# Moving four small pieces of a pass to other slots: gate activation, next batch's norms, query sum, a down product

## The chip, the core and the metric

The kernel runs on one core of one Trainium2 chip. The metric is device time in microseconds for one execution. TensorE is called PE here, VectorE DVE, ScalarE ACT, GpSimd POOL and SyncE SP, as in the profile. PE's clock has two levels, 2.4 and 1.2 GHz; the profile gives the granted clock as a share of the full one.

## What is computed

For 16 batches of 512 tokens of width 128, in float32:

```python
xn = layernorm(x)
s  = retention(xn)        # 16 heads, rotary q and k, decay mask, group norm per head, silu gate, output product
f  = ffn(xn):             # h = rmsnorm(xn); softmax attention with 16 heads; X = xn + ctx @ wo
                          # h2 = rmsnorm(X); router picks 2 of 8 experts; every expert and a shared one:
                          # silu(h2 @ gate) * (h2 @ up) @ down, weighted by the router, summed onto X
out = x + s * silu(f)
```

The 8 experts and the shared one are computed in full for all tokens, in 18 units of 128 hidden columns.

## The kernel before

Each engine has its own instruction stream, written out by hand as a function `iteration(i, A, Bs, C, last)`, called a pass here. Pass i works on three batches at once: the front part (A: norms, projections, retention, attention maxima and half of the attention) of batch i, the middle part (Bs: rest of the attention, residual, router, first expert units) of batch i-1, and the tail (C: last expert units, final sum) of batch i-2. There are 18 passes, 0 to 17; passes 2 to 14 have all three parts and a batch ahead.

A pass is cut into `K = 20` slots, the loop `for s in range(K)` that each engine runs with `if` lines that place a step in a slot. Where no step stands between, the order of the lines is the order in the engine's queue. Engines meet through semaphores that count steps. PSUM has eight banks, and `bank_free`, `bank_full` and `bank_read` wait for a bank's turn.

What a slot holds on PE, in order (lines 800 to 865): first half of the attention scores; first half of the maximum scores (slots 1 to 15); the expert unit's gate product; special steps; the down product of an earlier unit; second half of the scores; second half of the maximum scores and one head's retention scores; the unit's up product; special steps; the value product (`att_pv`, psum<-arena,vt) and the retention sums (`ret_sums`, psum<-rsc,vr). The scores have one pair of banks, so their second half waits until ACT has read the first half with its exps (L1309). `GAPS = (8, 16)` are the slots with no expert unit. A unit goes gate product on PE, tanh on ACT (L1382), gate's product on DVE (`gate`, L1106), up product on PE, up's product on DVE (`up`, L1112), weight on POOL (`weight`, L1595, a slot later), down product on PE two slots after the gate. Gate and up products share bank 6, so up waits for DVE's read of the gate.

DVE's steps in a slot: first row maximum (`row_max`, L1008), gate's product, second row maximum, mask of the retention scores (`ret_mask`, L969), up's product, then special ones. In slots 3, 7, 11 and 15 `maxima` (L1015 to L1018) follows the up's product.

The steps that the change moves:

- `next_input` does not exist before; its two transfers stand at the start of SP's pass (lines 478 to 483): the spill of `xn` of batch i, and the load of the next batch's `x_in`.
- `norm_stats(i + 1)` on DVE in slot 4 (L913, L916): mean and variance of the next batch. `norms(i + 1)` on POOL in slot 4 (L1492 to L1508): ten small operations on `lnc`, two of them powers. ACT's normalisations of that batch stand in slots 5 and 6 (L1246, L1253).
- `norm2` on DVE in slot 6 (L1055): four products of the residual with the RMS factor, which POOL's `norm2` (L1559 to L1563) makes in slot 5; on DVE it stands ahead of the unit's `gate`. PE's `h2_transposed` in slot 6 waits for it.
- `gate_silu` on DVE in slot 5 (L980): the retention gate's activation from ACT's tanh; POOL's first `scale` in slot 11 waits for it.
- `scale(i, 2)` on POOL in slot 17 (L1547 power, L1550, L1554): the group norm's third group of heads. `query_sum` (L1520) stands in slot 18, and ACT's `query_high` (L1277) at the end of slot 18 waits for it. `key_low` (L1526) and `query_low` (L1531) follow on POOL.
- the down product of the unit of slot 15 stands on PE in slot 17; slot 18 has none.

Of the kernel before, what the change touches and what calls it, by code (L numbers as in the profile page):

```python
# [32 lines left out]
B, S, D = 16, 512, 128  # L33
NT = S // P
# [17 lines left out]
CS = 9  # L52
GAPS = (8, 16)
# [54 lines left out]
def unit_at(s):  # L108

    s %= K  # L110
    if s in GAPS:
        return -1
    return [t for t in [*range(CS, K), *range(CS)] if t not in GAPS].index(s)
# [72 lines left out]
def build(nc, ins, tabs, out):  # L186
    with ExitStack() as ctx:
# [45 lines left out]
        x_in = sb("x_in", [P, NT, D])  # L233
# [3 lines left out]
        xn, hn = sb("xn", [P, NT, D]), sb("hn", [P, NT, D])  # L237
# [144 lines left out]
        flat = "p i n -> p (i n)"  # L382
# [4 lines left out]
        def _(sp):  # L387
# [4 lines left out]
            def x_tiles(b):  # L392
                return ins["x"][bass.ds(b, 1)].rearrange("o (i p) d -> p (o i) d", p=P)
# [40 lines left out]
            def spill_rotary(b):  # L434
# [5 lines left out]
                for k, (parts, dst) in enumerate((parts_k, parts_q)):  # L440
                    sp.wait_ge(*rlo_done.count(b, k + 1))
                    for n, part in enumerate(parts):
                        sp.dma_start(dst[:, n, :, :], rot[:, part, :]).then_inc(spilled_r.sem, 16)

            def slot_rotary(b, g):

                if g >= 2:
                    sp.wait_ge(*bank_full(f"rs{(g - 2) * HG + HG - 1}", b))
                elif b:
                    sp.wait_ge(*bank_full(f"rs{(g + 2) * HG + HG - 1}", b - 1))  # L450
                for src, dst in ((d_rq, rqp), (d_rk, rkp)):
                    for m in range(HG):
                        sp.dma_start(dst[SLOT * m:SLOT * m + ROWS, g % 2, :].bitcast(F32),
                                     src[g * HG + m].rearrange("k d s -> (k d) s")).then_inc(slot_r[g].sem, 16)
# [10 lines left out]
            def iteration(i, A, Bs, C, last=False):  # L465
                b, c = i - 1, i - 2
                ahead = A and not last
                tiles = "o p (i d) -> p (o i) d"
                if A:
                    xn_to = d_xn[bass.ds(i, 1)].rearrange("o p n -> p (o n)")  # L470
                    x_next = None if last else x_tiles(i + 1)
                if Bs:
                    s_to = d_s[bass.ds(b, 1)].rearrange("o p n -> p (o n)")
                    xn_from = d_xn[bass.ds(b, 1)].rearrange(tiles, d=D)
                if C:
                    s_from, x_again = d_s[bass.ds(c, 1)].rearrange(tiles, d=D), x_tiles(c)
                    out_to = out[bass.ds(c, 1)].rearrange("o (i p) d -> p (o i) d", p=P)
                if A:
                    sp.wait_ge(*xn_done.count(i, NT))
                    sp.dma_start(xn_to, xn[:].rearrange(flat)).then_inc(xn_spilled.sem, 16)  # L480
                    if not last:
                        sp.wait_ge(*hn_done.count(i, NT))
                        sp.dma_start(x_in[:], x_next).then_inc(x_ld.sem, 16)
                if A:
                    if Bs:
                        sp.wait_ge(*bank_full("sc11_1", b))
                    slot_group(i, 2)
                if Bs:
                    sp.wait_ge(*xn_spilled.count(b, 16))
                    sp.dma_start(xn_b[:], xn_from).then_inc(xn_b_ld.sem, 16)  # L490
                if C:
                    sp.wait_ge(*Yv.before(c))
                    sp.dma_start(x_res[:], x_again).then_inc(x_res_ld.sem, 16)
                    sp.wait_ge(*s_spilled.count(c, 16))
                    sp.dma_start(s_res[:], s_from).then_inc(s_res_ld.sem, 16)
                if A:
                    if Bs:
                        sp.wait_ge(*bank_full("sc15_1", i))
                    slot_group(i, 3)
                    slot_maxima(i, 0)  # L500
                if Bs:
                    sp.wait_ge(*bank_read("sp", i))
                    sp.dma_start(s_to, s_out[:].rearrange(flat)).then_inc(s_spilled.sem, 16)
                if A:
                    slot_rotary(i, 2)
                    slot_maxima(i, 1)
                if Bs:
                    sp.wait_ge(*bank_read("wT", i))
                    if C:
                        for k in range(WB):  # L510
                            sp.wait_ge(*w_bcast[k].count(c, w_bcast[k].per))
                    sp.dma_start(d_w, wTs).then_inc(w_spilled.sem, 16)
                if A:
                    slot_rotary(i, 3)
                    slot_maxima(i, 2)
                if C:
                    sp.wait_ge(*Yv.count(c, 3))
                    sp.dma_start(out_to, Y[:]).then_inc(stored.sem, 16)
                if ahead:
                    spill_qk(i + 1)  # L520
                if A:
                    slot_maxima(i, 3)
                if ahead:
                    sp.wait_ge(*bank_full("sc3_1", i))
                    sp.wait_ge(*spilled_a.count(i + 1, 96))
                    slot_group(i + 1, 0)
                    sp.wait_ge(*bank_full("sc7_1", i))
                    slot_group(i + 1, 1)
                    spill_rotary(i + 1)
                    sp.wait_ge(*spilled_r.count(i + 1, 96))  # L530
                    slot_rotary(i + 1, 0)
                    slot_rotary(i + 1, 1)

            spill_qk(0, first=True)
            sp.wait_ge(spilled_a.sem, 96)
            slot_group(0, 0)
# [10 lines left out]
        def _(pe):  # L547
# [236 lines left out]
            def iteration(i, A, Bs, C, last=False):  # L784
# [5 lines left out]
                for s in range(K):  # L790
# [2 lines left out]
                    m, of = (s + H - NT, b) if early else (s - LAG, i)  # L793
                    unit, units = unit_at(s), (b if s >= CS else c)
                    has_unit = (Bs if s >= CS else C) and unit >= 0
                    last_unit, of_last = unit_at(s - 2), (b if s - 2 >= CS else c)
                    has_down = (Bs if s - 2 >= CS else C) and last_unit >= 0
                    if s == LAG and A:
                        pe.wait_ge(*bank_read("av", i))
# [84 lines left out]
        def _(v):  # L884
# [241 lines left out]
            def iteration(i, A, Bs, C, last=False):  # L1126
                b, c = i - 1, i - 2
                ahead = A and not last
                for s in range(K):
# [11 lines left out]
                        context(i, i, 0)  # L1141
                    if A and s == 16:
                        context(i, i, 1)
                    if Bs and s == 6:
                        norm2(i)
                    if Bs and s == 7:
                        split_h2(i)
                        retention_out(i)
                    if has_unit:
                        gate(units, unit)  # L1150
                    if Bs and s == 5:
                        residual(i, C)
                    if Bs and s == 8:
# [32 lines left out]
                        states(i, 2)  # L1186
                    if A and s == 3:
                        gates(i, 1)
                    if A and s == 5:
                        gate_silu(i)  # L1190
                    if ahead and s == 4:
                        norm_stats(i + 1)
                    if Bs and s == 9:
                        router_weights(b)
                    if C and s == 10:
# [286 lines left out]
        def _(p):  # L1482
# [114 lines left out]
            def iteration(i, A, Bs, C, last=False):  # L1597
                b, c = i - 1, i - 2
                ahead = A and not last
                for s in range(K):  # L1600
# [8 lines left out]
                        key_low(i + 1)  # L1609
                    if ahead and s == 19:  # L1610
                        query_low(i + 1)
                    if ahead and s == 4:
                        norms(i + 1)
                    if A and s in (8, 12, 16):
                        square(i, s // NT - 2)
                    if Bs and s == 0:
# [6 lines left out]
                        norm2(b)  # L1623
                    if Bs and s == 9:
                        combine(b)
                    if A and s in (11, 13, 17):
                        scale(i, {11: 0, 13: 1, 17: 2}[s])
                    if Bs and s == 1:
                        scale(b, G - 1)

# [54 lines left out]
```

## Time and profile before

| | us |
|---|---|
| median of 3 runs (2128.28 to 2134.56) | 2133.79 |
| the profiled execution, its own time | 2130.51 |
| its span, first to last instruction | 2128.2 |
| PE busy | 1989.2 |
| DVE busy | 1598.8 |
| ACT busy | 1008.4 |
| POOL busy | 876.2 |

A slot is read off PE's stream: it begins with the first scores (psum<-aqp,akp) or, in slots 4 to 7, with the first maximum scores (psum<-akp,aqp). Pass 4 begins at 514.98 and ends at 640.43; its slots 5 to 8 begin at 546.37, 552.52, 559.68 and 568.16, its slots 17 to 19 at 621.41, 628.66 and 633.86. The number in square brackets on a timeline row is the idle time ahead of the instruction, with what ended it.

### The profile page before, as it was taken

The numbers are of one execution on the slowest core, as the hardware profiler recorded it, in microseconds if no ns is written. First come the engines' busy times: TensorE is split into PE (matmuls) and PEld (weight loads), VectorE is DVE, ScalarE is ACT, GpSimd is POOL, SyncE is SP. The second block draws the span as 40 slices with busy tenths as digits, with TensorE's granted clock in tenths as the row PEclk, the third lists the DMA queues.
The fourth block names the chain that finished last, engine by engine and source line by source line (L and its number), as shares of the span: only waits on it lengthen the run. The fifth ranks groups of instructions, "written<-read, shape, count | busy, mean of one in ns | idle before, by whom it ended". The sixth has DMA issues, their size and how long they took to land.

```text
span 2128.2 us, 36652 instructions
## 1 busy us (share of the span) xinstructions
PE 1989.2 (93%) x13408; PEld 1105.8 (52%) x13408; DVE 1598.8 (75%) x2802; ACT 1008.4 (47%) x1623; POOL 876.2 (41%) x872
## 2 busy tenths in 40 slices
PE   5888999999999999999999999999999999999987
PEld 2435455554555555455555545555465555545544
DVE  6657688786968878697786868878687886868745
ACT  2344545444454545445454544545444454544532
POOL 3232433534354443434434353353425434343434
PEclk7688999999999999999999999999999999999999
DMA  7031322414123141312314132231412314132101
GB/s 226 26 106 38 99 83 64 121 34 137 41 86 106 44 141 38 119 60 79 105 43 149 37 102 77 67 117 37 142 32 79 105 43 149 37 110 65 51 24 60
DMA packets 127043, 174.52 MB, mean 82 GB/s; under 512 B 21521, under 2 KB 50961, under 8 KB 126865
## 3 DMA queue, kind: packets, MB, share of 16 engines
q1 hardware_dynamic: 106848, 137.23, 21.2%
q10 hardware_dynamic: 20016, 34.95, 5.4%
q8 instruction: 108, 1.77, 0.3%
q14 instruction: 71, 0.57, 0.1%
HBM read 107.87 MB, written 64.23 MB: 81 GB/s over the span
## 4 chain that ended last, share of the span: by engine, by line
PE 72%; POOL 9%; DVE 8%; issue 5%; ACT 4%; DMA 1%; DVEq 1%; SPq 0%; ACTq 0%; POOLq 0%
PE psum L551 67%; PE psum L557 3%; ACT arena L1309 2%; DVE hid L1106 2%; POOL hid L1595 2%; PE psum L713 2%; DVE mx L1008 2%; POOL gn L1547 1%; DVE xn_b L1055 1%; ACT hid L1382 1%; DVE rsc L969 1%; POOL lnc L1494 1%; POOL lnc L1502 1%; POOL rs L1563 1%; POOL rs L1561 1%
## 5 line engine op out<-in xcount | busy, mean ns | idle before, releaser
L1309 ACT ACTIVATE arena<-psum 128x1024 f32<-128x1024 f32 x512 | 525.0, 1025 | 437.3 <-PE psum L551 432.9
L1008 DVE TENSOR_REDUCE mx<-psum 128x2 f32<-128x1024 f32 x512 | 624.8, 1221 | 111.0 <-PE psum L551 107.1
L1595 POOL TENSOR_TENSOR hid<-hid,wbc 128x512 f32<-128x512 f32 x256 | 335.4, 1313 | 349.5 <-DVE hid L1112 326.7
L1106 DVE SCALAR_TENSOR_TENSOR hid<-hid,psum 128x512 f32<-128x512 f32 x288 | 197.1, 684 | 200.7 <-ACT hid L1382 200.6
L1547 POOL TENSOR_TENSOR gn<-gn,neghalf 128x16 f32<-128x16 f32 x64 | 186.2, 2909 | 363.7 <-DVE gn L993 363.7
L551 PE MATMUL psum<-hid,w_down 128*128 128x512 f32 x576 | 298.6, 600 | 2.8 <-POOL hid L1595 2.4
L551 PE MATMUL psum<-arena,vt 128*26 128x512 f32 x2048 | 284.4, 628 | 17.2 <-ACT arena L1309 17.0
L551 PE MATMUL psum<-aqp,akp 26*128 26x512 f32 x1024 | 260.9, 505 | 22.6 <-ACT arena L1309 22.0
L551 PE MATMUL psum<-akp,aqp 24*128 24x512 f32 x1024 | 267.8, 513 | 8.6 <-DMA akp<-d_ak 8.6
L551 PEld LDWEIGHTS psum<-aqp,akp 26*128 26x128 f32 x1024 | 96.2, 185 | 284.0 <-issue 163.3
L1112 DVE TENSOR_TENSOR hid<-hid,psum 128x512 f32<-128x512 f32 x288 | 195.8, 680 | 31.1 <-PE psum L551 30.7
L1382 ACT ACTIVATE hid<-psum 128x512 f32<-128x512 f32 x288 | 170.6, 592 | 77.4 <-PE psum L551 75.3
L969 DVE TENSOR_TENSOR rsc<-psum,causal 128x512 f32<-128x512 f32 x256 | 174.9, 683 | 34.6 <-PE psum L551 34.5
L551 PE MATMUL psum<-h_hi,w_up_hi 128*128 128x512 f32 x288 | 149.6, 519 | 31.8 <-DVE hid L1106 30.3
L551 PEld LDWEIGHTS psum<-rqp,rkp 24*128 24x128 f32 x1024 | 149.5, 191 | 19.1 <-issue 8.3
L551 PE MATMUL psum<-rqp,rkp 24*128 24x128 f32 x1024 | 153.5, 270 | 2.5 <-ACT Us L1331 1.6
L551 PE MATMUL psum<-h_hi,w_gate_hi 128*128 128x512 f32 x288 | 144.2, 501 | 1.5 <-DVE hid L1112 1.5
L551 PEld LDWEIGHTS psum<-akp,aqp 24*128 24x128 f32 x1024 | 99.4, 188 | 85.9 <-issue 71.4
L551 PEld LDWEIGHTS psum<-rsc,vr 128*17 128x17 f32 x2048 | 53.6, 100 | 169.7 <-DVE rsc L969 112.0
L551 PE MATMUL psum<-rsc,vr 128*17 128x128 f32 x2048 | 109.3, 286 | 20.1 <-DVE rsc L969 20.1
L1299 ACT CAST rows_T<-psum 8x512 fp32r<-8x512 f32 x64 | 36.9, 576 | 179.4 <-PE psum L557 179.4
L551 PEld LDWEIGHTS psum<-hid,w_down 128*128 128x128 f32 x576 | 101.0, 191 | 35.3 <-issue 16.8
(181 smaller groups left out, 3049.3 us busy)
## 6 DMA issues: line engine op xcount, KB each, us to landing
wbc<-d_w ACTq DMA_DIRECT2D x128, 256.0 KB, 3.3
aqp<-d_aq SPq DMA_DIRECT2D x256, 48.0 KB
akp<-d_ak SPq DMA_DIRECT2D x256, 48.0 KB
d_rk<-rot SPq DMA_DIRECT2D x48, 256.0 KB, 3.2
d_rq<-rot SPq DMA_DIRECT2D x48, 256.0 KB, 3.5
rqp<-d_rq SPq DMA_DIRECT2D x256, 48.0 KB
rkp<-d_rk SPq DMA_DIRECT2D x256, 48.0 KB
d_aq<-aq_hi SPq DMA_DIRECT2D x32, 256.0 KB, 3.0
```

Of the source, the lines that this page charges most:

```text
L551: return pe.matmul(o, l, r, start=start, stop=stop, **kw)
L557: ins_ = pe.transpose(bankof(use, t)[0:rows, i * P:(i + 1) * P], src(i), ident[:])
L713: ins_ = pe.transpose(bankof(use)[:, k * P:(k + 1) * P], Os[:, k * P:(k + 1) * P], ident[:])
L969: v.tensor_tensor(rsc[:, h % 2, :].rearrange(cs, c=NT), bankof(use).rearrange(cs, c=NT), causal[:].unsqueeze(1).to_broadcast([P, NT, P]), ...
L1008: v.tensor_reduce(mx[:, i, h:h + 2], pair(use, b), AX_X, ALU.max).then_inc(*read(use, b))
L1106: v.scalar_tensor_tensor(t, t, 1.0, bankof(f"ga{u}", b), ALU.add, ALU.mult).then_inc(*read(f"ga{u}", b))
L1112: v.tensor_tensor(t, t, bankof(f"up{u}", b), ALU.mult).then_inc(*read(f"up{u}", b))
L1299: a.copy(mTs, bankof(f"mT{g}")[0:2 * HG, :]).then_inc(*read(f"mT{g}"))
L1309: a.activation(PT[:, k:k + 2, :], pair(use), ACT.Exp).then_inc(*read(use))
L1382: a.activation(hid[:, u % 3, :], bankof(f"ga{u}", b), ACT.Tanh, scale=0.5).then_inc(th2.sem, 1)
L1547: p.tensor_tensor(factor, var, neghalf[:, 0:NT * HG].rearrange("p (c m) -> p c m", c=NT), ALU.pow).then_inc(gnp.sem, 1)
L1595: p.tensor_tensor(t, t, wbc[:, e % WB, :], ALU.mult).then_inc(hidw.sem, 1)
```

## The change

The load of x and the spill of xn become a function `next_input`, called once ahead of the first batch and then in each pass, for the batch after, behind the spill of the retention output. The norm statistics and POOL's norms of batch i+2 are made in slots 14 and 15 of pass i (batch 1's stay in slot 4 of pass 0). On DVE `norm2` goes behind the unit's gate product in slot 6, and `gate_silu` from slot 5 to the end of slot 7. On POOL `scale(i, 2)` goes from slot 17 to the end of slot 19, behind `query_sum`. On PE the down product of slot 15's unit goes from slot 17 to slot 18.

```diff
@@ SP
+            def next_input(b):
+                sp.wait_ge(*xn_done.count(b, NT))
+                sp.dma_start(d_xn[bass.ds(b, 1)].rearrange("o p n -> p (o n)"), xn[:].rearrange(flat)).then_inc(xn_spilled.sem, 16)
+                if b < B - 1:
+                    sp.wait_ge(*hn_done.count(b, NT))
+                    sp.dma_start(x_in[:], x_tiles(b + 1)).then_inc(x_ld.sem, 16)
...
-                if A:
-                    sp.wait_ge(*xn_done.count(i, NT))
-                    sp.dma_start(xn_to, xn[:].rearrange(flat)).then_inc(xn_spilled.sem, 16)
-                    if not last:
-                        sp.wait_ge(*hn_done.count(i, NT))
-                        sp.dma_start(x_in[:], x_next).then_inc(x_ld.sem, 16)
...
                     sp.dma_start(s_to, s_out[:].rearrange(flat)).then_inc(s_spilled.sem, 16)
+                if ahead:
+                    next_input(i + 1)
                 if A:
                     slot_rotary(i, 2)
...
+            next_input(0)
             spill_qk(0, first=True)
@@ PE
-                    last_unit, of_last = unit_at(s - 2), (b if s - 2 >= CS else c)
+                    made = {GAPS[1] + 1: GAPS[1], GAPS[1] + 2: GAPS[1] - 1}.get(s, s - 2)
+                    last_unit, of_last = unit_at(made), (b if made >= CS else c)
@@ DVE
-                    if Bs and s == 6:
-                        norm2(i)
...
                     if has_unit:
                         gate(units, unit)
+                    if Bs and s == 6:
+                        norm2(i)
...
-                    if A and s == 5:
+                    if A and s == 7:
                         gate_silu(i)
-                    if ahead and s == 4:
-                        norm_stats(i + 1)
+                    if i == 0 and s == 4:
+                        norm_stats(1)
+                    if A and i + 2 < B and s == 14:
+                        norm_stats(i + 2)
@@ POOL
-                    if ahead and s == 4:
-                        norms(i + 1)
+                    if i == 0 and s == 4:
+                        norms(1)
+                    if A and i + 2 < B and s == 15:
+                        norms(i + 2)
...
-                    if A and s in (11, 13, 17):
-                        scale(i, {11: 0, 13: 1, 17: 2}[s])
+                    if A and s in (11, 13, 19):
+                        scale(i, {11: 0, 13: 1, 19: 2}[s])
```

## Rows read from the trace of the kernel before

**Rows 1.** The page, busy us, share of the span and instructions of each engine

```profile
PE 1989.2 (93%) x13408; PEld 1105.8 (52%) x13408; DVE 1598.8 (75%) x2802; ACT 1008.4 (47%) x1623; POOL 876.2 (41%) x872
```

**Rows 2.** Windows: passes 2 to 14, pass 4; length, engines' busy, clock, DMA share, GB/s

```profile
262.46:1905.33 1642.87, 1577.42 (x10897) 880.94 (x10894) 1293.75 (x2262) 810.78 (x1313) 703.15 (x703) 0.99 0.28 83
514.98:640.43 125.45, 119.99 (x842) 67.21 (x839) 99.50 (x174) 62.41 (x101) 54.10 (x55) 1.00 0.28 83
```

**Rows 3.** Windows, slots 6, 8, 17, 18 and 19 of pass 4

```profile
552.52:559.68 7.16, 5.69 (x46) 3.79 (x43) 7.09 (x10) 3.84 (x8) 3.39 (x4) 1.00 0.00 1
...
568.16:573.71 5.55, 4.73 (x45) 2.51 (x45) 4.38 (x15) 2.63 (x5) 0.61 (x1) 1.00 0.03 8
...
621.41:628.66 7.25, 7.25 (x48) 3.91 (x47) 4.42 (x9) 3.54 (x5) 0.67 (x2) 1.00 0.45 145
628.66:633.86 5.20, 4.59 (x39) 2.46 (x36) 2.13 (x4) 2.54 (x3) 4.98 (x4) 1.00 0.35 106
633.86:640.43 6.57, 5.48 (x42) 2.84 (x39) 1.98 (x3) 3.06 (x4) 5.65 (x6) 1.00 0.52 148
```

**Rows 4.** Windows, slots 6, 8 and 19 of pass 15, the last with a batch

```profile
1942.91:1948.95 6.04, 5.63 (x47) 3.79 (x44) 6.01 (x10) 1.94 (x3) 2.25 (x2) 1.00 0.02 4
1957.41:1964.33 6.92, 6.35 (x46) 3.31 (x46) 4.39 (x15) 2.63 (x5) 0.61 (x1) 0.75 0.02 5
2019.79:2025.12 5.33, 5.33 (x43) 2.85 (x40) 2.07 (x3) 2.54 (x3) 2.36 (x3) 1.00 0.16 49
```

**Rows 5.** Timeline of POOL, slots 17 to 19 of pass 4

```profile
628.29 2.91 POOL L1547 TENSOR_TENSOR gn<-gn,neghalf 128x16 f32<-128x16 f32 x1 [6.58 <-DVE gn L993]
...
633.99 1.28 POOL L1520 TENSOR_TENSOR qd<-rot 128x512 f32<-128x512 f32 x1
```

**Rows 6.** Timeline of ACT, slot 19 of pass 4

```profile
635.30 0.62 ACT L1277 CAST rot<-qd 128x512 fp32r<-128x512 f32 x1 [3.39 <-POOL qd L1520]
```

**Rows 7.** Timeline of DVE, slots 5 and 6 of pass 4

```profile
552.42 1.25 DVE L980 SCALAR_TENSOR_TENSOR gin<-rot,gin 128x1024 f32<-128x1024 f32 x1
...
554.85 1.88 DVE L1055 TENSOR_SCALAR xn_b<-X,rs 128x128 f32<-128x128 f32 x4
```

**Rows 8.** Timeline of POOL, slots 5 and 6 of pass 4

```profile
547.13 0.20 POOL L1492 TENSOR_TENSOR lnc<-mv,consts 128x4 f32<-128x4 f32 x1 [7.14 <-DVE mv L916]
...
551.17 1.27 POOL L1595 TENSOR_TENSOR hid<-hid,wbc 128x512 f32<-128x512 f32 x1
...
553.81 1.01 POOL L1563 TENSOR_TENSOR rs<-rs,neghalf 128x4 f32<-128x4 f32 x1
554.79 1.28 POOL L1595 TENSOR_TENSOR hid<-hid,wbc 128x512 f32<-128x512 f32 x1
```

**Rows 9.** Timeline of DVE, slot 6 of pass 15

```profile
1945.07 0.86 DVE L1055 TENSOR_SCALAR xn_b<-X,rs 128x128 f32<-128x128 f32 x4
```

**Rows 10.** Timeline of PE, slot 17 of pass 4

```profile
624.36 1.02 PE L551 MATMUL psum<-hid,w_down 128*128 128x512 f32 x2
625.31 0.50 PE L551 MATMUL psum<-aqp,akp 26*128 26x512 f32 x2
```

**Rows 11.** Timeline of DVE, slots 7 and 8 of pass 4

```profile
567.90 0.16 DVE L1018 SCALAR_TENSOR_TENSOR m<-mx,m_hi 128x16 f32<-128x16 f32 x1
568.74 1.23 DVE L1008 TENSOR_REDUCE mx<-psum 128x2 f32<-128x1024 f32 x1 [0.67 <-PE psum L551]
```

**Rows 12.** Timeline of ACT, slot 8 of pass 4

```profile
570.32 0.23 ACT L1349 ACTIVATE lg<-lg 128x32 f32<-128x32 f32 x1 [0.25 <-DVE lg L1072]
```

**Rows 13.** Timeline of DVE, slots 4 and 5 of pass 4

```profile
545.74 0.87 DVE L913 BATCH_NORM_STATS2 stats<-x_in 128x6 f32<-128x128 f32 x4
546.67 0.38 DVE L916 BATCH_NORM_AGGREGATE mv<-stats 128x2 f32<-128x6 f32 x4
```

**Rows 14.** Timeline of DVE, slot 15 of pass 4

```profile
607.95 1.23 DVE L1008 TENSOR_REDUCE mx<-psum 128x2 f32<-128x1024 f32 x1 [0.73 <-PE psum L551]
```

**Rows 15.** Windows, part of the start, 21 to 24 us

```profile
21.00:24.00 3.00, 2.78 (x9) 1.02 (x8) 2.15 (x3) 0.43 (x1) 1.27 (x1) 1.00 1.08 395
```

More of the change, by code:

```diff
@@ L468, in iteration @@
                 tiles = "o p (i d) -> p (o i) d"
-                if A:
-                    xn_to = d_xn[bass.ds(i, 1)].rearrange("o p n -> p (o n)")
-                    x_next = None if last else x_tiles(i + 1)
                 if Bs:
@@ L477, in iteration @@
                     out_to = out[bass.ds(c, 1)].rearrange("o (i p) d -> p (o i) d", p=P)
-                if A:
-                    sp.wait_ge(*xn_done.count(i, NT))
-                    sp.dma_start(xn_to, xn[:].rearrange(flat)).then_inc(xn_spilled.sem, 16)
-                    if not last:
-                        sp.wait_ge(*hn_done.count(i, NT))
-                        sp.dma_start(x_in[:], x_next).then_inc(x_ld.sem, 16)
                 if A:
```

## The prediction

> **What bounds the kernel now.** I read the busy shares first, then cut the steady passes into slots with the windows view, then read the timeline of the slots that are longer than their matmuls explain. PE is busy for 93% of the span, DVE for 75% [rows 1]. Passes 2 to 14 take 1642.87 us, 126.4 each; pass 4, at the full clock, takes 125.45, of which PE is busy 119.99 [rows 2]. So PE's instruction stream is the bound, and only three things can be won: the 5.5 us a pass in which PE visibly waits, the smaller pauses inside its busy time, and the stretches at the low clock. 13 x 125.45 = 1630.9, so low clock costs 1642.87 - 1630.9 = 12.0 us over these passes (mean clock 0.99).
>
> Where PE waits in pass 4: slot 6 lasts 7.16 us with 5.69 of PE, slot 8 5.55 with 4.73, slots 18 and 19 5.20 and 6.57 with 4.59 and 5.48; slot 17 has none, 7.25 of 7.25 [rows 3]. These are the slots that the change touches.
>
> **Slots 17 to 19: query sum and down product.** In slot 17 POOL starts the power of the third group's scaling at 628.29; it lasts 2.91, two multiplies and a weight multiply follow, and the query sum starts only at 633.99 and ends at 635.27 [rows 5]. ScalarE's high part of the query, which stands at the end of slot 18 in its queue, waits 3.39 us for that sum [rows 6], and behind it stand the exps of slot 19: that is PE's gap in slot 19. With the scaling moved to slot 19, POOL meets in slot 18 only a weight multiply (about 1.3) ahead of the sum; its inputs are rotated in slot 17. So the sum is done some 5 us earlier, before ScalarE has finished slot 18's exps, and the wait is gone. What is late next: nothing on ScalarE; the scaling (2.91 and two multiplies, some 4.3 us) now runs from late in slot 19 into the next pass, where a weight multiply queues behind it, but that one's down product stands only in slot 1, a slot of some 5 to 7 us later.
>
> The down product of slot 15's unit leaves slot 17: there PE goes from it to the next scores in 625.31 - 624.36 = 0.95 us [rows 10], with no wait, so slot 17 becomes 7.25 - 0.95 = 6.30. In slot 18 it stands between gate and second scores, just where PE waits for exps and then for the gate's product on DVE. Slot 19 of pass 15 has the same products, one down among them, and no query work behind it: 5.33 us [rows 4]. I take that for slots 18 and 19. Sum: 19.02 before (7.25 + 5.20 + 6.57), 6.30 + 5.33 + 5.33 = 16.96 after, 2.06 less; the passes 1 to 14 have it: **-28.8 us**. Bounds: nothing of slot 19's 6.57 - 5.33 = 1.24 is won (a rival, below), or all.
>
> **Slot 6: norm statistics a batch ahead, norm products behind the gate's.** DVE's norm products start at 554.85, when POOL's power for them ends (553.81 + 1.01) [rows 7, 8]. POOL is late since the next batch's ten norm operations (from 547.13) and the weight multiply behind them (551.17) stand ahead [rows 8]. Then the four products take 1.88, though the same four take 0.86 in pass 15 [rows 7, 9]: they meet POOL's weight multiply of 554.79, 1.28 long [rows 8]. The gate's product waits behind, and with it the up product on PE. Pass 15 has no next batch, so no norm operations: its slot 6 lasts 6.04 us [rows 4]. With the norms gone the factors are ready before the gate's tanh, and POOL is through with the weight by then. Putting the products behind the gate's lets up go at once, but the second row maximum, then the mask, end at the same time, since that maximum waits for its scores on PE: so I count 6.04 and nothing more. 7.16 - 6.04 = 1.12; passes 1 to 14: **-15.7 us**. In pass 1 it may be more, as slots 0 to 8 have no experts there. Leaving slot 4 also takes 1.3 us of statistics from DVE [rows 13], for which I count nothing: slot 5 waits for masks that follow PE's scores.
>
> Here the Trainium skill can be weighed (SBUF — State Buffer, Who interferes with whom): a DVE operation in a two-port mode, tensor_scalar among them, and a GpSimd operation lock each other out for a whole instruction. The trace agrees, 1.88 against 0.86.
>
> **Slot 8: gate activation.** The activation lasts 1.25 on DVE [rows 7]. From slot 5 it pushed back only slot 6's first row maximum, and DVE's end of slot 6 was set by the norm products. In slot 7 it comes behind the negated maxima, whose last operation ends at 567.90 + 0.16 = 568.06; the first row maximum of slot 8 waited 0.67 for PE until 568.74 [rows 11]. So that maximum starts at 569.31, 0.57 late. Behind it on DVE stands the router's shift, ScalarE's router exponential waits 0.25 for it already [rows 12], and the second exps stand behind that; PE's value product waits for them. So slot 8 takes the 0.57 in full: passes 2 to 15, **+8.0 us**. Bounds: 0 if PE's pause covers it, and 1.25.
>
> **Slot 14: norm statistics and POOL's norms.** On DVE the statistics last from 545.74 to 547.05, 1.31 us [rows 13]. At the end of slot 14 they have 0.73 of idle time ahead of the first row maximum of slot 15 [rows 14], which so comes 1.31 - 0.73 = 0.58 late. What of that reaches PE no row tells: nothing, if PE's down product, which stands between that maximum's scores and the next ones, and DVE's wait for the tanh take it; all, otherwise. DVE has more such pauses in slot 15, so I take 0.1 a pass, for 13 passes **+1.3 us**. The far bound: no row shows the statistics beside POOL multiplies. If one of them waits as the first norm product did (1.88 - 0.86 = 1.02), it is 13 x 1.02 = 13 us. I stay near the low end, as their own row (0.87 for four) is nearest.
>
> By the same section of the Trainium skill, a DVE instruction with one SBUF input outside the two-port modes never contends with GpSimd; by it the price stays at 0.1; with L1055's row it would be 1.02. No row here shows the statistics beside POOL work.
>
> On POOL the ten operations, 551.17 - 547.13 = 4.0 us [rows 8], go into slots 15 and 16; the weight multiply of slot 15's unit falls behind them by some 2.3 us, but its down product is now in slot 18. SyncE's queue: the spill of xn and the load of x, with their waits on ScalarE's norms of slots 5 and 6, move from the pass's start to slot 7, ahead of the third group's rotary loads, which PE wants in slot 12. Nothing.
>
> **Start.** For batch 0 these two transfers now stand ahead of the six spills that PE's first scores wait for. DMA is full there (share 1.08, 395 GB/s [rows 15]): 2 x 262 KB / 395 GB/s = 1.3 us, **+1.3**. Bounds 0.8 (the two issues) and 3.
>
> **Clock.** The low stretches in these passes come in slots 18, 19 and 6, where PE paused. With most pauses gone I count two thirds of 12.0: **-8 us**. Bounds 0 and 12.
>
> **Sum**: -28.8 - 15.7 + 8.0 + 1.3 + 1.3 - 8.0 = -41.9, made against the profiled execution (2130.51, its span 2128.2): 2130.51 - 41.9 = **2089 us**. The median of the runs, 2133.79, lies 3.3 above that execution; as low clock differs from run to run and most of it should go, I leave the 3.3 out.
>
> **Rivals.**
> - *The low clock moves to slot 8.* The activation widens PE's pause there to about 1 us, after the router's tiny products. Pass 15's slot 8 shows it: clock 0.75, 6.92 us against 5.55 [rows 3, 4]. 1.37 x 14 = 19 more: 2108. If it lasts twice as long and the 8 us are not won either, 38 + 8 more: 2135, no change. Against it: most slots 8 now stay at 1.00 with a pause of 0.8 (5.55 - 4.73).
> - *The change doesn't do what it says in slot 19*: the query sum still comes late, behind the weight multiply. 1.24 x 14 = 17 and the 8 us of clock: 2114. Against: the sum has 5 us to spare.
> - *One of the statistics waits for POOL*, 1.02 in each of 13 passes: 2102. Against it speaks the even length of the four in slot 4.
> - *The activation is hidden*, as PE's own pause of 0.8 in slot 8 takes it: 2081. Against: that pause is the wait for the very exps that it delays.
> - *Slower*: the four statistics each wait for a POOL operation, 4 x 1.02 = 4.1 us in slot 14, on a DVE that paces slot 15: 13 x 4.1 = 53, 2142. It decides from 41.9 / 13 = 3.2 us a pass. Against: POOL has only two or three operations there.
>
> **How the numbers follow.** Forecast 0.53; low clock in slot 8 0.13 (2108) and 0.05 (2135); slot 19 unchanged 0.10; one statistics wait 0.08; activation hidden 0.07; slower 0.04. The range takes all but the long form and the slower one: from 2081 less the last 4 us of low clock and some 4 of pass 1, 2073, to 2114. 0.3%, about what a measurement of this kernel can tell, is 6.4 us: faster 0.91, same 0.05, slower 0.04.
>
> **What would show it.** Right: in a pass at the full clock, slot 17 6.3, slots 18 and 19 5.3, slot 6 6.0, slot 8 6.1, slot 15 longer by no more than 0.2; no wait of the query's high part for the query sum; norm products in 0.9. Wrong: a wait of ScalarE in slot 19, a statistics group longer than 1.4, a clock below 1.00 in most slots 8.

## The result and the profile after

The changed kernel takes 2082.06 us (median, 2075.85 to 2084.75), beside 2134.18 of the kernel before on the same chip: a ratio of 0.9751, 95% interval 0.9715 to 0.9787. Forecast were 2089, worked out as 41.9 us less than the profiled execution of the kernel before (2130.51). The medians differ by 52, and the profiled execution of the changed kernel took 2075.85 us, 54.7 less; its span is 2073.5. It is the fastest of four.

From the page of the changed kernel, the busy shares and the chain that ended last by engine (they answer to [rows 1]):

```profile
PE 1969.4 (95%) x13408; PEld 1097.2 (53%) x13408; DVE 1583.9 (76%) x2802; ACT 1004.7 (48%) x1623; POOL 861.8 (42%) x872
...
PE 79%; DVE 10%; issue 5%; ACT 4%; DMA 1%; POOL 1%; SPq 0%; POOLq 0%; ACTq 0%; DVEq 0%
```

PE executes the same 13408 matmuls and is the bound as before; POOL has 1% of the chain. The windows view of the changed kernel: 24 to 28 us of the start, pass 1 and its slots 6 and 7, passes 2 to 14, pass 5 (wholly at the full clock) and its slots 6 and 8, then slots 9, 17, 18 and 19 of pass 4. The columns are those of [rows 2].

```profile
24.00:28.00 4.00, 0.14 (x2) 0.00 (x0) 3.54 (x5) 2.64 (x3) 3.72 (x3) 0.73 1.07 398
...
147.91:258.15 110.24, 102.96 (x769) 56.29 (x766) 84.84 (x156) 56.51 (x90) 37.89 (x42) 0.97 0.27 77
175.35:179.22 3.87, 3.34 (x39) 2.44 (x36) 3.84 (x8) 3.87 (x12) 1.41 (x3) 1.00 0.00 0
179.22:186.20 6.98, 6.09 (x61) 5.18 (x58) 6.29 (x10) 2.27 (x4) 0.00 (x0) 1.00 0.41 126
258.15:1854.10 1595.95, 1562.08 (x10897) 875.77 (x10894) 1276.30 (x2254) 806.94 (x1313) 688.30 (x693) 1.00 0.29 86
626.39:749.08 122.69, 120.12 (x842) 67.37 (x839) 98.19 (x174) 62.04 (x101) 53.07 (x55) 1.00 0.28 85
663.93:669.98 6.05, 5.64 (x46) 3.81 (x43) 5.12 (x9) 3.52 (x8) 1.42 (x2) 1.00 0.00 0
678.46:684.24 5.78, 5.09 (x46) 2.59 (x46) 5.25 (x15) 2.52 (x5) 0.61 (x1) 1.00 0.12 35
...
561.40:566.85 5.45, 5.45 (x43) 2.96 (x42) 5.35 (x18) 3.56 (x6) 0.00 (x0) 1.00 0.04 9
...
609.15:615.56 6.41, 6.41 (x45) 3.54 (x45) 4.23 (x8) 3.54 (x5) 1.29 (x2) 1.00 0.50 148
615.56:620.89 5.33, 5.33 (x41) 2.83 (x38) 3.00 (x5) 3.04 (x4) 3.31 (x4) 1.00 0.46 120
620.89:626.39 5.50, 5.41 (x41) 2.84 (x38) 2.07 (x3) 2.54 (x3) 5.42 (x4) 1.00 0.89 283
```

A steady pass, one at the full clock from end to end, went from 125.45 [rows 2] to 122.69: slots 17 to 19 from 19.02 to 17.07 (6.41 + 5.33 + 5.33; slot 19 is 5.50 in pass 4 alone), slot 6 from 7.16 to 6.05, slot 8 from 5.55 to 5.78 and slot 9 from 5.39 to 5.45. That is 1.95 + 1.11 - 0.23 - 0.06 = 2.77 of the 2.76. The windows of the kernel before for pass 1 and its slots 6 and 7, which stand in no group above:

```profile
145.00:262.46 117.46, 105.94 (x769) 58.25 (x766) 85.02 (x156) 56.41 (x90) 40.45 (x44) 0.94 0.25 77
172.62:179.42 6.80, 4.21 (x38) 2.88 (x35) 5.38 (x9) 4.38 (x11) 3.49 (x8) 0.78 0.00 0
179.42:188.15 8.73, 7.84 (x63) 6.74 (x60) 4.64 (x8) 1.76 (x3) 0.00 (x0) 0.78 0.21 66
```

The whole span, stretch by stretch, after less before: start +1.62 (34.43 for 32.81), pass 0 +1.29 (113.48 for 112.19), pass 1 -7.22, passes 2 to 14 -46.92, pass 15 +0.3 (120.11 for 119.79), what follows it -3.8 (99.29 for 103.08). The sum is -54.7, the difference of the spans 2128.2 and 2073.5. Of passes 2 to 14, 13 x 2.76 = 35.9 is the steady pass and the other 11.0 is low clock: 12.0 before, 1595.95 - 13 x 122.69 = 1.0 after.

The timelines of the changed kernel, first DVE in slots 6, 7, 8 and 14 of pass 4, then ACT in slots 8 and 18, then POOL in slots 5, 14, 18 and 19:

```profile
543.76 0.87 DVE L1058 TENSOR_SCALAR xn_b<-X,rs 128x128 f32<-128x128 f32 x4
544.71 1.23 DVE L1011 TENSOR_REDUCE mx<-psum 128x2 f32<-128x1024 f32 x1
...
555.45 1.21 DVE L983 SCALAR_TENSOR_TENSOR gin<-rot,gin 128x1024 f32<-128x1024 f32 x1
556.59 1.21 DVE L1011 TENSOR_REDUCE mx<-psum 128x2 f32<-128x1024 f32 x1
...
594.90 0.87 DVE L916 BATCH_NORM_STATS2 stats<-x_in 128x6 f32<-128x128 f32 x4
...
558.15 0.23 ACT L1354 ACTIVATE lg<-lg 128x32 f32<-128x32 f32 x1 [0.62 <-DVE lg L1075]
...
619.21 0.61 ACT L1282 CAST rot<-qd 128x512 fp32r<-128x512 f32 x1
...
540.26 1.01 POOL L1568 TENSOR_TENSOR rs<-rs,neghalf 128x4 f32<-128x4 f32 x1
...
594.78 1.28 POOL L1600 TENSOR_TENSOR hid<-hid,wbc 128x512 f32<-128x512 f32 x1
...
615.81 1.28 POOL L1525 TENSOR_TENSOR qd<-rot 128x512 f32<-128x512 f32 x1
...
622.81 2.90 POOL L1552 TENSOR_TENSOR gn<-gn,neghalf 128x16 f32<-128x16 f32 x1
```

Compared with [rows 5, 6], the query sum starts at 615.81, 0.25 into slot 18, where it started 0.13 into slot 19 before; the high part of the query at 619.21 has no wait, where it waited 3.39. The power of 2.90 comes behind both. Compared with [rows 7, 8], the power for the norm products is done at 540.26 + 1.01 = 541.27, 0.17 into slot 6, where it was done 2.30 into it; the four products take 0.87 for 1.88, and the second row maximum of the slot starts 3.61 after the slot for 4.73 (552.52 to 557.25). Compared with [rows 11, 12], the first row maximum of slot 8 starts 0.97 into the slot for 0.58, and the router exponential has waited 0.62 for 0.25.

### The profile page after: what moved, and what is told of

It is laid out like the page before. It is cut to its first block, busy times and chain, and to the rows that moved or that the text cites. A ratio compares the mean times of both kernels' runs of the same rounds, so it can differ in the third digit from the quotient of the medians.

```text
span 2073.5 us, 36652 instructions
## 1 busy us (share of the span) xinstructions
PE 1969.4 (95%) x13408; PEld 1097.2 (53%) x13408; DVE 1583.9 (76%) x2802; ACT 1004.7 (48%) x1623; POOL 861.8 (42%) x872
## 4 chain that ended last, share of the span: by engine, by line
PE 79%; DVE 10%; issue 5%; ACT 4%; DMA 1%; POOL 1%; SPq 0%; POOLq 0%; ACTq 0%; DVEq 0%
PE psum L553 74%; PE psum L559 4%; DVE mx L1011 3%; ACT arena L1314 2%; DVE rsc L972 2%; DVE hid L1109 2%; PE psum L715 2%; DVE m L1020 1%; DVE gin L983 1%; ACT hid L1387 1%; DVE hid L1115 1%; DVE s_out L1003 1%; POOL hid L1600 0%; ACT Os L1318 0%; DMA sin_k<-tab_sin_k 0%
## 5 line engine op out<-in xcount | busy, mean ns | idle before, releaser
L1011 DVE TENSOR_REDUCE mx<-psum 128x2 f32<-128x1024 f32 x512 | 625.0, 1221 | 113.6 <-PE psum L553 108.4
L553 PE MATMUL psum<-arena,vt 128*26 128x512 f32 x2048 | 278.8, 617 | 16.3 <-ACT arena L1314 16.3
```

Source lines behind the costliest of these rows:

```text
L553: return pe.matmul(o, l, r, start=start, stop=stop, **kw)
L1011: v.tensor_reduce(mx[:, i, h:h + 2], pair(use, b), AX_X, ALU.max).then_inc(*read(use, b))
```

## The experiments

All edits are against the changed kernel unless it says otherwise; "a pass" is a steady one at the full clock. The ratios are to the kernel before.

**The scaling back in slot 17**, ahead of the query sum.

```diff
-                    if A and s in (11, 13, 19):
-                        scale(i, {11: 0, 13: 1, 19: 2}[s])
+                    if A and s in (11, 13, 17):
+                        scale(i, {11: 0, 13: 1, 17: 2}[s])
```

> The changed kernel with one edit undone: the third group's scaling stands on POOL in slot 17 again, ahead of the query sum. Theory (the query sum's lateness holds up ScalarE's exps of slot 19): in a pass at the full clock slot 19 goes from 5.33 back to about 6.6 us, ScalarE's high part of the query waits over 2 us for the sum again, slots 17 and 18 stay at 6.4 and 5.3; 14 passes x 1.2 = 17 us, and some low clock comes back in slots 18 and 19: 2097 to 2110 us. Rival (the move of the down product did it, and the query's order matters little): 2082 us, slot 19 at 5.3.

Measured: 2111.57 us, 0.9879 (0.9847 to 0.9911), just above the range of the theory. Its windows for passes 2 to 14 and for slots 18 and 19 of pass 6, then ACT's and POOL's timeline there:

```profile
266.90:1884.41 1617.51, 1570.95 (x10897) 878.28 (x10894) 1265.21 (x2254) 807.42 (x1313) 688.94 (x693) 1.00 0.29 85
...
877.17:882.50 5.33, 5.33 (x41) 2.84 (x38) 2.25 (x4) 2.54 (x3) 5.11 (x4) 1.00 0.46 122
882.50:888.96 6.46, 5.48 (x43) 2.84 (x40) 1.97 (x3) 3.05 (x4) 5.57 (x6) 1.00 0.51 165
```

```profile
883.83 0.62 ACT L1282 CAST rot<-qd 128x512 fp32r<-128x512 f32 x1 [2.90 <-POOL qd L1525]
...
876.83 2.91 POOL L1552 TENSOR_TENSOR gn<-gn,neghalf 128x16 f32<-128x16 f32 x1 [5.74 <-DVE gn L996]
...
882.51 1.29 POOL L1525 TENSOR_TENSOR qd<-rot 128x512 f32<-128x512 f32 x1
```

The wait of the query's high part is back (2.90) and slot 19 with it (6.46), while slots 17 (6.39) and 18 stay as in the changed kernel. Passes 2 to 14 are 21.6 longer than in the changed kernel: 13 x 1.13 = 14.7 is slot 19 itself, the rest is mostly low clock, in slot 19 of passes 3, 5, 7, 9 and 14 (7.4 to 7.6 there) and in the slot that follows it.

**The same edit alone**, made to the kernel before: the scaling in slot 19, all else as it was.

> The kernel before with one edit: the third group's scaling on POOL moved from slot 17 to slot 19, behind the query sum. Theory: slot 19 from 6.57 to 5.33, slots 17 and 18 as before (7.25, 5.2), 14 x 1.24 = 17 us, and most of the low clock in slots 18 and 19 goes as well, some 8 us: 2106 to 2112 us. Rival (the low clock comes from slot 18's two pauses without a down product, not from slot 19's): the low clock stays, 2117 us.

Measured: 2116.42, 0.9924 (0.9898 to 0.9950). Windows of passes 2 to 14, and of slots 18 and 19 of pass 6:

```profile
261.17:1886.45 1625.28, 1568.53 (x10898) 878.63 (x10896) 1303.37 (x2262) 809.36 (x1313) 702.27 (x703) 0.99 0.29 84
...
875.08:880.29 5.21, 4.61 (x39) 2.45 (x36) 2.89 (x5) 3.04 (x4) 3.30 (x4) 1.00 0.50 123
880.29:885.62 5.33, 5.33 (x41) 2.84 (x38) 2.07 (x3) 2.54 (x3) 5.25 (x4) 1.00 0.85 266
```

Slot 19 is 5.33 and a steady pass 124.22 (pass 8), so 13 x 1.23 = 16.0 of the 17.6 that passes 2 to 14 lose. The low clock stays, in slots 6 and 18, where PE still pauses (1625.28 - 13 x 124.22 = 10.4 of the 12.0): the rival was nearer on that point.

**The down product back in slot 17.**

```diff
-                    made = {GAPS[1] + 1: GAPS[1], GAPS[1] + 2: GAPS[1] - 1}.get(s, s - 2)
-                    last_unit, of_last = unit_at(made), (b if made >= CS else c)
+                    last_unit, of_last = unit_at(s - 2), (b if s - 2 >= CS else c)
```

> The changed kernel with one edit undone: the down product of slot 15's unit stands in slot 17 again. Theory (in slot 18 it fills pauses of PE, in slot 17 it only adds 0.95 us): slot 17 goes from 6.40 to about 7.3, slot 18 from 5.33 only to about 5.1, as PE waits there for exps and for the gate's product again; 0.7 us a pass, 14 passes: about 2092 us, perhaps some low clock more. Rival (PE's work is the same sum wherever it stands): slot 17 longer and slot 18 shorter by the same 0.9, 2082 us.

Measured: 2096.06, 0.9819 (0.9802 to 0.9837). Windows of passes 2 to 14 and of slots 17 and 18 of pass 6:

```profile
261.89:1873.83 1611.94, 1570.05 (x10899) 877.30 (x10896) 1277.31 (x2254) 806.42 (x1313) 688.15 (x693) 1.00 0.29 85
...
863.03:870.28 7.25, 7.25 (x47) 3.92 (x46) 4.42 (x8) 3.53 (x5) 1.29 (x2) 1.00 0.50 140
870.28:875.50 5.22, 4.62 (x40) 2.47 (x38) 2.89 (x5) 3.04 (x4) 3.32 (x4) 1.00 0.40 115
```

Slot 17 takes the product back in full (+0.84) and slot 18 gets only 0.11 shorter: the pause of 0.6 in slot 18 was the cover. A steady pass takes 123.44. The pause costs a second time: slot 18 is partly at the low clock in passes 4, 7, 10 and 12 (6.7 to 6.8), and 1611.94 - 13 x 123.44 = 7.2 is lost to it.

**The gate activation back in slot 5.**

```diff
-                    if A and s == 7:
+                    if A and s == 5:
                         gate_silu(i)
```

> The changed kernel with one edit undone: the gate activation stands in slot 5 again. Theory (in slot 7 it delays slot 8's first row maximum and so the router's exponential and the second exps; in slot 5 it is covered once the norms are gone): slot 8 back from 5.78 to 5.55, slot 9 from 5.46 to 5.39, slot 6 stays at 6.05; 14 x 0.3 = 4 us less, 2078 us. Rival (with the norm products behind the gate's, the activation in slot 5 pushes slot 6's row maximum, gate and products back): slot 6 longer by 0.3 or more, 2082 us or slower.

Measured: 2079.05 (2074.35 to 2083.68), 0.9749 (0.9724 to 0.9775). A pass takes 122.35, slot 8 is back at 5.55 and slot 9 at 5.38, and slot 6 stays at 6.05. Passes 2 to 14 take 1591.76 in place of 1595.95: the 4 us stand in the trace, the medians alone would not carry them.

**Three edits, one slot.** Norms a batch ahead, the activation's move, and the order of the norm products all reach slot 6. I undid them singly, in pairs, and left each alone; the other edits stay. First the order undone (norm products ahead of the gate's product again):

```diff
+                    if Bs and s == 6:
+                        norm2(i)
                     if has_unit:
                         gate(units, unit)
-                    if Bs and s == 6:
-                        norm2(i)
```

> The changed kernel with one edit undone: the norm products stand ahead of the gate's product in slot 6 again. Theory (slot 6 was won by taking the norms off POOL; the order of the two on DVE is worth nothing, since the second row maximum waits for PE's scores): slot 6 stays at 6.05, 2082 us. Rival (the order was what let the up product start): slot 6 longer by 0.5 to 1.1 us, 2089 to 2097 us.

Measured: 2085.02, 0.9760 (0.9733 to 0.9788); slot 6 6.05, a pass 122.69 as in the changed kernel. What follows pass 15 takes 102.39 for 99.29 (more on that below). Then the norms undone:

```diff
-                    if i == 0 and s == 4:
-                        norm_stats(1)
-                    if A and i + 2 < B and s == 14:
-                        norm_stats(i + 2)
+                    if ahead and s == 4:
+                        norm_stats(i + 1)
...
-                    if i == 0 and s == 4:
-                        norms(1)
-                    if A and i + 2 < B and s == 15:
-                        norms(i + 2)
+                    if ahead and s == 4:
+                        norms(i + 1)
```

> The changed kernel with the norms undone: norm statistics on DVE and the ten norm operations on POOL stand in slot 4 for the next batch again; the norm products stay behind the gate's, the activation in slot 7. Theory 1 (the norms on POOL ahead of the RMS factors are what made slot 6 long): slot 6 from 6.05 back to about 7, 2095 us. Theory 2 (two edits cover the same wait: behind the gate's product, and with the activation out of slot 5, the norm products come late enough for POOL to be done): slot 6 about 6.1, 2083 us.

Measured: 2088.94, 0.9791 (0.9760 to 0.9821). Slot 6 is still 6.05 and a pass 122.70: in the steady pass the norms are not missed. What is longer lies mostly in the first two passes: pass 0 takes 117.08 for 113.48, at a clock of 0.59 for 0.65, and pass 1 116.08 for 110.24, at 0.91 for 0.97. These two passes differ from execution to execution (below), so this is not shown to come from the norms. Then both of these diffs together, so that the activation alone is moved:

> The changed kernel with the norms in slot 4 again and the norm products ahead of the gate's again; the activation stays in slot 7. Theory 1 (norms alone): the same as with the norms undone, slot 6 about 7, 2095 us. Theory 2 (either edit does it): only now slot 6 is long, 6.6 to 7.1 us, since the first norm product waits for POOL's weight multiply and the gate's product behind it: 2090 to 2095 us.

Measured: 2086.90, 0.9791 (0.9763 to 0.9820), slot 6 at 6.30: both expectations missed. Then the order alone (the diffs of norms and activation undone) and the norms alone (those of order and activation undone):

> Of the three edits that touch slot 6 this keeps one: norm products behind the gate's product. The norm statistics and norms are back in slot 4 of the pass before, the gate activation is back in slot 5. Query sum and down product as in the changed kernel. Theory 1 (POOL's factor chain, late by the ten norm operations and by the operation that the activation holds up, decides slot 6, and the order of DVE alone does not help, since the second row maximum waits for the norm products in either order): slot 6 stays at 6.9 to 7.2, slot 8 5.55, a pass 123.3 to 123.5, 2092 to 2100. Theory 2 (any one of the three edits is enough): slot 6 at 6.05 to 6.3, a pass 122.4 to 122.6, 2081 to 2088.

> Of the three edits that touch slot 6 this keeps one: norm statistics and norms a batch ahead. Gate activation back in slot 5, norm products ahead of the gate's product again. Theory of the prediction (the norms on POOL are what makes the factors late; without them slot 6 goes as in the last pass of the kernel before): slot 6 at 6.04, slot 8 5.55, a pass 122.4, 2079 to 2086. Rival (the activation is the cause, by the POOL operation that it holds up): slot 6 stays at 6.6 to 7.1, a pass 123.0 to 123.5, 2088 to 2095.

Measured: order alone 2090.32, 0.9798 (0.9777 to 0.9819); norms alone 2081.41, 0.9759 (0.9739 to 0.9779). The norms alone do what the prediction's theory said; the order alone falls between its two theories, with slot 6 at 6.56. Slot 6 of pass 5, and what DVE and POOL do there, first with the order alone:

```profile
671.73:678.29 6.56, 5.63 (x45) 3.80 (x42) 6.54 (x10) 3.85 (x8) 3.39 (x4) 1.00 0.00 0
```

```profile
671.63 1.26 DVE L983 SCALAR_TENSOR_TENSOR gin<-rot,gin 128x1024 f32<-128x1024 f32 x1
...
674.54 1.41 DVE L1058 TENSOR_SCALAR xn_b<-X,rs 128x128 f32<-128x128 f32 x4
675.87 1.21 DVE L1011 TENSOR_REDUCE mx<-psum 128x2 f32<-128x1024 f32 x1
...
671.89 1.05 POOL L1564 TENSOR_TENSOR rs<-rs,consts 128x4 f32<-128x4 f32 x1
673.02 1.01 POOL L1566 TENSOR_TENSOR rs<-rs,neghalf 128x4 f32<-128x4 f32 x1
```

with the activation's move alone:

```profile
666.92:673.22 6.30, 5.71 (x47) 3.80 (x44) 5.73 (x9) 3.84 (x8) 2.52 (x4) 1.00 0.00 0
```

```profile
668.60 1.67 DVE L1058 TENSOR_SCALAR xn_b<-X,rs 128x128 f32<-128x128 f32 x4
...
670.79 1.21 DVE L1011 TENSOR_REDUCE mx<-psum 128x2 f32<-128x1024 f32 x1
...
667.08 0.20 POOL L1564 TENSOR_TENSOR rs<-rs,consts 128x4 f32<-128x4 f32 x1
667.36 1.01 POOL L1566 TENSOR_TENSOR rs<-rs,neghalf 128x4 f32<-128x4 f32 x1
```

and with the norms alone:

```profile
665.68:671.72 6.04, 5.63 (x45) 3.79 (x42) 6.02 (x10) 3.51 (x8) 2.25 (x2) 1.00 0.00 0
```

```profile
667.85 0.87 DVE L1058 TENSOR_SCALAR xn_b<-X,rs 128x128 f32<-128x128 f32 x4
...
669.28 1.23 DVE L1011 TENSOR_REDUCE mx<-psum 128x2 f32<-128x1024 f32 x1
...
664.83 1.01 POOL L1568 TENSOR_TENSOR rs<-rs,neghalf 128x4 f32<-128x4 f32 x1
665.81 2.12 POOL L1600 TENSOR_TENSOR hid<-hid,wbc 128x512 f32<-128x512 f32 x1
```

In all of them slot 6 ends 2.42 to 2.44 after the start of its second row maximum. That start is what the edits move, counted from the slot's start: 4.73 in the kernel before, 4.14 with the order alone, 3.87 with the activation's move alone, 3.60 with the norms alone and 3.61 with all three. So:

| moved | slot 6 | a pass |
|---|---|---|
| none (kernel before) | 7.16 | 125.45 |
| order alone | 6.56 | 122.88 |
| activation alone | 6.30 | 122.94 |
| norms alone | 6.04 | 122.36 |
| activation and order | 6.05 | 122.70 |
| activation and norms | 6.05 | 122.69 |
| norms and order | 6.05 | 122.35 |
| all three | 6.05 | 122.69 |

(A pass of the kernel before also has the old slots 17 to 19.) The norms alone give all of it, any two give all of it, and beside the norms the activation in slot 7 only costs, 0.33 a pass.

**The start.** Activation in slot 5, and the two transfers of the next batch's input issued just ahead of the loop over the passes, so behind the first spills and the first rotary loads.

```diff
-            next_input(0)
             spill_qk(0, first=True)
...
             slot_rotary(0, 0)
             slot_rotary(0, 1)
+            next_input(0)
             iterations(sp, iteration)
```

> The changed kernel with the gate activation in slot 5 and with batch 1's spill of xn and load of x issued behind the rotary loads of the first two groups, so behind the six spills at the start. Theory (the two transfers stand ahead of the spills that PE's first scores wait for, and cost the start 1.6): the first slot begins at 32.8 in place of 34.4, the rest as with the activation in slot 5, 2076 to 2078. Rival (the start is bound by something else, or the transfers then collide with the first groups' loads): it begins at 34.0 or later, 2079 to 2081.

Measured: 2072.69 (2072.11 to 2082.75), 0.9730 (0.9701 to 0.9759). The times overlap with those of the activation in slot 5 alone (2074.35 to 2083.68), so the gain is read off the trace: the first slot begins at 32.42, in place of 34.43 in the changed kernel and 34.22 with the activation alone. Its windows for 24 to 28 us:

```profile
24.00:28.00 4.00, 0.17 (x2) 0.00 (x0) 3.54 (x5) 2.64 (x3) 3.73 (x3) 1.00 0.74 286
```

In the changed kernel the DMA engines are still full there (1.07, 398 GB/s, its windows above); here they are at 0.74.

**The masks ahead of the second row maximum**, in slots 4 to 6, with the activation in slot 5.

```diff
+                    first = lean(i, s) or s in (4, 5, 6)
-                    if A and s >= NT and lean(i, s):
+                    if A and s >= NT and first:
                         ret_mask(i, s - NT)
                     if A and s < H:
                         row_max(i, s, 0)
-                    if A and s >= NT and not lean(i, s):
+                    if A and s >= NT and not first:
                         ret_mask(i, s - NT)
```

> The changed kernel with the activation in slot 5 and, on DVE in slots 4 to 6, the mask of the retention scores ahead of the second row maximum (those slots have no value product, so PE's retention sums wait for the mask: 0.20, 0.64 and 0.42 us). Theory: slot 5 shorter by up to 0.6, slot 6 by up to 0.4, slot 4 by 0.2, together 0.7 to 1.2 us a pass, 2064 to 2070 us. Rival (the row maximum that now comes last pushes the next slot's first one, and PE waits for its bank there): as much is lost as won, 2079 us.

Measured: 2076.71, 0.9735 (0.9708 to 0.9761). Slots 4 to 6 take 6.70, 5.97 and 5.98 for 6.96, 6.14 and 6.05, but slot 7 takes 8.63 for 8.47, so a pass is 0.33 shorter (122.03 for 122.36), less than the 0.7 to 1.2 expected: a third of the 0.50 won comes back in slot 7.

**Both together**, mask order and start:

> Activation in slot 5, masks ahead of the second row maximum in slots 4 to 6, and the start of the previous kernel of this call, all three. If the parts add up: first slot at 32.8, a pass 122.0, 2074 to 2076, the fastest so far. If the low clock of passes 0 and 1 takes it back: 2077 to 2080 with a pass still at 122.0.

Measured: 2072.09 (2069.93 to 2077.16), 0.9708 (0.9692 to 0.9725), the lowest median here, though its interval meets that of the changed kernel. First slot at 32.24, a pass 122.05, so passes 2 to 14 take 1587.37, 8.6 less than in the changed kernel. The profiled execution is the slowest of the four (2077.16): its passes 0 and 1 are 117.51 and 118.38, for 113.48 and 110.24, at a clock of 0.59 and 0.89 for 0.65 and 0.97, 12.2 longer, which is more than the start (2.2) and the steady passes (8.6) won. The kernel with the mask order alone has 117.06 and 118.48 there; whether the new order brings this is not shown, as pass 0 also takes 117.8 with the scaling back in slot 17, under the old order.

## Why the prediction was right, and where it was not

**Slots 17 to 19**: -2.06 a pass forecast, -1.95 measured (slot 17 6.41 for 6.30). The mechanism is shown from both sides: the scaling back brings slot 19's wait back, the scaling alone removes it, and the down product back lengthens slot 17 by 0.84 while slot 18 gives back 0.11.

**Slot 6**: -1.12 forecast, -1.11 measured, and the reason given, the norms, is enough alone (6.04). What the prediction left out is that it is not the only reason. It named two delays of the factors, the ten norm operations and the weight multiply behind them, and passed over a third, which lay behind the left-out lines of [rows 8]. POOL's timeline of the kernel before has there:

```profile
552.68 1.05 POOL L1561 TENSOR_TENSOR rs<-rs,consts 128x4 f32<-128x4 f32 x1
```

The activation, on DVE from 552.42 to 553.67 [rows 7], held this operation, which ends at 553.73. In the kernel with the order alone it is 1.05 again. It is 0.20 where the activation has left slot 5, and with the norms alone, where POOL is past it before the activation starts. Moving the activation away also lets the first row maximum of slot 6 start 0.54 into the slot in place of 1.08. So each of the other two edits gives half or more of the slot by itself, and "nothing more" for the order holds only beside another edit: alone it gives 0.60 in a pass, and in pass 16 it counts again (below).

The Trainium skill (SBUF — State Buffer, Who interferes with whom) says that a DVE operation with both inputs in SBUF contends with a GpSimd operation that reads SBUF. The activation reads two such tiles, and the trace agrees: 1.05 us for 0.20.

**Slot 8**: this term was mis-sized. +0.57 forecast for slot 8, +8.0 in all; measured 0.23 there and 0.06 in slot 9, 0.29 x 14 = 4.1. The step that failed is "slot 8 takes the 0.57 in full". The activation started 0.08 before the end of the negated maxima (555.45 for 555.53), and the row maximum 0.07 before that of the activation (556.59 for 556.66), where the prediction set them end to end; so the row maximum came 0.39 late, not 0.57; the router exponential 0.37; and the second exps, which before stood 0.26 behind that exponential and now start 0.14 behind it, 0.25. The activation out of slot 7 wins back 0.33 a pass, as said.

**Slots 14 and 15**: +0.1 forecast, 0 measured (slot 15 5.34 before, 5.33 after). The statistics take 0.87 at 594.90, beside a POOL multiply of 594.78 that lasts 1.28 as ever; neither holds the other, so both rivals built on that wait fall. The Trainium skill's rule in the same section, no contention for a DVE operation with one SBUF input outside the two-port modes, agrees with this row, if the statistics are such an operation, which the row by itself doesn't tell.

**Start**: +1.3 forecast, +1.6 measured, and undoing it gives 1.8 to 2.0 back. Over the kernels with the two transfers ahead the first slot begins at 33.6 to 34.6, over those without at 32.2 to 32.8.

**Clock**: mis-sized. 8 of the 12.0 forecast, 11.0 won: in passes 2 to 14 nearly nothing is left. The runs with one pause put back bear this out: low clock comes in slots where PE still pauses, or just behind them (slot 19 in the first, slot 18 in the second, slots 6 and 18 with the query sum alone), and there in some of the passes only. But not every pause brings it. With the order alone slot 6 still has 0.93 us without PE, and passes 2 to 14 lose 0.9 to low clock (1598.33 - 13 x 122.88); slot 18's pause of 0.6, put back, came with 7.2. What sets the one apart from the other stays open. The rival of low clock in slot 8 did not come in passes 2 to 14: PE's pause there is 0.69 (5.78 with 5.09 of PE), where it was 0.82, and not the 1 us that the rival counted on.

**Pass 1** has the largest miss: the text gave it no more than a steady share, with "it may be more". 7.2 were won there: about 2 in slots 17 to 19 as in every pass, and 4.7 in slots 6 and 7, from 6.80 to 3.87 and from 8.73 to 6.98, both from a clock of 0.78 to 1.00. With the norms ahead and the old mask order pass 1 takes 110.2 to 114.9 in the profiled executions, with the norms in slot 4 114.8 to 117.9; the two ranges touch, and the two kernels with the new mask order take 118.4 and 118.5 there. Slot 8 of pass 1 begins 38.3 to 40.3 into the pass in the four kernels that move both norms and activation, and 42.2 to 45.9 into it in the ten others, so both moves seem to bear on it; how much each did stays open. The changed kernel's 110.2 is the lowest of all and the next is 113.6, so a part of the 7.2 may be the luck of this one execution.

**Behind pass 15** 3.8 were won, with a clock of 0.97 for 0.94, and the prediction has no term for it. Here its "nothing more" for the order of the norm products fails. Pass 16 has no front part, and in its slot 6 PE's up product waits for the gate's product on DVE, which stood behind the norm products. First the kernel before, then the changed one:

```profile
2058.83 0.50 PE L551 MATMUL psum<-h_hi,w_up_hi 128*128 128x512 f32 x1 [2.42 <-DVE hid L1106]
```

```profile
2006.06 0.50 PE L553 MATMUL psum<-h_hi,w_up_hi 128*128 128x512 f32 x1 [0.55 <-DVE hid L1109]
```

With the order alone undone the wait is 2.41 again. What follows pass 15 takes 102.3 to 103.1 in the five kernels with the norm products ahead of the gate's product, and 99.3 to 101.4 in the nine with them behind it.

The misses of 3 us and more (slot 8, clock, pass 1, what follows pass 15) all lie on the side of more gain; they make up most of the way from 41.9 forecast to 54.7.

## What to carry to other kernels

When several edits of a change reach the same slot, take the one instruction whose start sets the slot's end, and write its start under each edit alone: the gains don't add, and an edit that helps alone can cost in company, as the activation's move did here. Taking away a pause of PE can be worth more than its length: here low clock followed some pauses in some passes, and with those of slots 6, 18 and 19 gone or shorter nearly all of the 12.0 us came back, though slot 8's pause stayed. A transfer that is put ahead of others in a queue that is full costs at least its bytes over the measured rate: 1.3 us by that sum, 1.6 to 2.0 in these traces.

## What the runs showed of the hardware

That a DVE operation over 1024 columns with two SBUF inputs stretches an operation of four columns on POOL beside it to five times its length (1.05 us for 0.20) was in the trace of before, unread. The same activation lengthens a weight multiply on POOL from 1.28 to 2.12 in the kernel with the norms alone, at no cost to the slot, as nothing waits for that multiply yet. And the low clock of passes 2 to 14 went with pauses of PE, but not with each of them: 12.0 us before, 10.4 with slot 19's pause gone, 7.2 with only slot 18's put back, 1.0 after, with slot 8's still there, and 0.9 with the order alone, with part of slot 6's there too.
